# The product with G ahead of both banks of the z product instead of between them: a fused attention and FFN kernel on one core

## The chip, the cores and the metric

The kernel runs on one core of one Trainium2 chip. The metric is the device time of one execution in microseconds (us). TensorE is called PE, and its weight loads PEld; VectorE is DVE, ScalarE is ACT, GpSimd is POOL, and SP is the engine that issues most DMAs.

## The reference, cut to what matters

Eight sequences of 1024 rows and 128 channels go through a linear attention block and an FFN block, each with a residual and layer norms.

```python
q, k1, k2, v1, v2 = [x + x @ W.T + b for each of the five]      # split into 16 heads of 8
S1 = k1^T v1 / n ;  S2 = k2^T v2 / n                            # per head, 8x8
S12 = S1 * S2
out = q@S1*v2m*g1 + S12.sum(2)*g2 + q@S2*v1m*g3 + q@S12*g4      # v1m, v2m: means over the rows
a = (layernorm(out)*ln_g + ln_b) @ Wo.T + bo
x = layernorm(x + a)                                            # end of the attention block
h = relu(x @ w1[0] + b1[0]);  y = layernorm(x + h @ w2[0] + b2[0]) * gamma + beta   # only expert 0 counts
return layernorm(x + y)
```

Since k and v are linear in x, S1 and S2 of a sequence follow from the 128x128 Gram matrix G = x^T x (and the column sums of x). From G the kernel makes, once for each sequence, one matrix by which all rows of that sequence are multiplied.

## The kernel before

**Tiling.** The 8 sequences are cut into 16 groups of 512 rows, two to a sequence. A loop over steps n = -2 to 15 is written out on every engine; in a step, different engines stand at different groups. In step n, PE makes for group n+1 the product z (two PSUM banks, `z_ps0` and `z_ps1`, eight matmuls of 128x256 each), for group n the FFN's first layer (`up`, four blocks of three 128x512 matmuls) and second layer (`down`, 64 matmuls), turns x of group n+2, and turns x1 (the attention's result) of group n+1.

**The chain for a sequence.** Its parts run interleaved with the groups. `gram` makes G of sequence b (eight matmuls into a PSUM bank), and ACT copies it to SBUF as `G_sb[b]` and counts `G_out` up (`gram_out`, line 629). `gram_av` (line 1010) multiplies G by the weights of k and v into `prep_ps` and raises `ev_done`. DVE makes `E_sb` of it (line 806). `ak_e` (line 1048) multiplies E; DVE makes `S_sb`; POOL makes `M_sb`; `attention_matrix` and `centered` make the final matrix, which ACT and DVE copy to `PQ_hi` and `PQ_lo`. The z product of that sequence's groups uses them.

**Where in the steps.** `gram_av`, `ak_e`, `attention_matrix` and `centered` of sequence b = (n+2)/2 stand in the even steps n = 2, 4, 6, 8, 10 and 12 (`st.prep`), and in steps before the loop is in full run (-2 and -1, which the change leaves alone). `gram` of sequences 5, 6 and 7 stands at the end of steps 1, 3 and 5, that is, as the last of PE's work ahead of steps 2, 4 and 6: four matmuls, the turning of x1, and four matmuls. These three Gram matrices go into `prep_ps`, the bank into which `gram_av` writes as well.

**What sets the order.** Every engine runs its instructions in the order of the code; semaphores tie the engines. The waits that bear on the change:

- `gram_av(b)` waits for `G_out` at `min(8, b + 4)` (line 1014). For b = 2, 3, 4 (steps 2, 4, 6) that is ACT's copy of the Gram matrix 5, 6, 7, the one that PE has just ended; for b = 5, 6, 7 (steps 8, 10, 12) it is 8 again.
- `product` (line 1065) waits for `PQ_hi`, `PQ_lo` and `xT_lo`, which are made earlier, and raises `z_done` after each bank. Its `middle` is called after the first bank.
- ACT in step n: std of the previous group, then `squares` (line 589: each bank after its `z_done`), then the four relus, then others; at the step's end the copy of x1T, then that of G.
- DVE in step n: normalizes `y2n` of the previous group (line 742), then E (after `ev_done`, line 801), then statistics, then S (after `ak_e`).

Of the kernel before, what the change touches and what calls it, by code (L numbers as in the profile page):

```python
# [46 lines left out]
def build(nc, x, Wq, bq, Wk1, bk1, Wk2, bk2, Wv1, bv1, Wv2, bv2, g1, g2, g3, g4, ln_g, ln_b, Wo, bo,  # L47
# [11 lines left out]
    with ctx:  # L59
# [207 lines left out]
        def wait(eng, s, value):  # L267

            if isinstance(value, int) and value <= 0:
                return  # L270
            eng.wait_ge(s, value)
# [41 lines left out]
        def ev_bank(b):  # L313

            return up_ps[2] if b == 1 else prep_ps
# [629 lines left out]
        def _(pe):  # L945
            def mm(o, lhsT, rhs, start=True, stop=True):
                return pe.matmul(o, lhsT, rhs, start=start, stop=stop)  # L947

            def keep_warm(times):

                for _ in range(times):
                    mm(down_ps[:, 0:128], ident[:, :], ident[:, :])

            def turn_kv():
                pe.wait_ge(kv_loaded, 16 * 4)
                for i in range(4):
                    last = pe.transpose(kv_ps[:, i, :], w_raw[:, i, :], ident[:, :])
                last.then_inc(kv_turned, 1)

            def turn_o():  # L960
                pe.wait_ge(qo_loaded, 16 * 2)
                pe.transpose(down_ps[:, 0:128], w_raw[:, 4, :], ident[:, :]).then_inc(o_turned, 1)

            def turn_vectors():

                pe.wait_ge(vec_loaded, VECTORS)
                pe.transpose(vec_ps[:, 0:3], vec_rows[:, :], ident[0:3, 0:3])
                mm(vec_ps[:, 3:67], scale_row[:, :], g_row[:, :, :].rearrange("p i h -> p (i h)")).then_inc(vec_turned, 1)
# [14 lines left out]
            def gram(b, tiles):  # L983

                pe.wait_ge(x_loaded[b], 16)
                if b == 4:
                    pe.wait_ge(G_out, 3)
                if b >= EARLY:
                    pe.wait_ge(PQfix_out, b - EARLY + 2)
                for t in tiles:  # L990
                    last = mm(gram_bank(b)[:, 0:XW], X[:, b, t, 0:C], X[:, b, t, :],
                              start=(t == 0), stop=(t == SEQ_TILES - 1))
                if tiles[-1] == SEQ_TILES - 1:
                    last.then_inc(gram_done, 1)
# [15 lines left out]
            def gram_av(b):  # L1010

                if b >= 2:

                    wait(pe, G_out, min(BATCHES, b + 4))
                    if b == 5:
                        pe.wait_ge(rows_out, 2)
                    mm(prep_ps[:, 0:256], G_sb[:, b, 0:C], A_kv[:, 0:2, :].rearrange("p j c -> p (j c)")).then_inc(ev_done, 1)
                    return
                wait(pe, G_out, b + 1)
                mm(ev_bank(b)[:, 0:256], G_sb[:, b, 0:C], A_kv[:, 0:2, :].rearrange("p j c -> p (j c)"))  # L1020
                mm(ev_bank(b)[:, 256:512], G_sb[:, b, C:C + 1].to_broadcast([128, 128]),
                   A_kv[:, 1:3, :].rearrange("p j c -> p (j c)")).then_inc(ev_done, 1)
# [42 lines left out]
            def product(m, b, middle=None):  # L1065


                wait(pe, PQhi_out, b + 1)
                wait(pe, x1_out, m)
                wait(pe, xTlo_out, m + 1)  # L1070
                for t in range(TILES):
                    o = z_ps[t // 2][:, t % 2 * 256:t % 2 * 256 + 256]
                    part = slice(t * TILE, (t + 1) * TILE)
                    mm(o, xT_hi[:, part], PQ_hi[:, 0:256], start=True, stop=False)
                    mm(o, xT_lo[:, part], PQ_hi[:, 0:256], start=False, stop=False)
                    wait(pe, PQlo_out, b + 1)
                    mm(o, xT_hi[:, part], PQ_lo[:, :], start=False, stop=False)
                    wait(pe, PQfix_out, b + 1)
                    last = mm(o, spread64[:, :], PQ_hi[:, 256:512], start=False, stop=True)
                    if t % 2 == 1:  # L1080
                        last.then_inc(z_done, 1)
                    if t == 1 and middle is not None:
                        middle()

            def turn_x(m):

                b, g = m // SEQ_GROUPS, m % SEQ_GROUPS
                pe.wait_ge(x_loaded[b], 16)
                wait(pe, x1lo_out, m - 1)
                for t in range(TILES):  # L1090
                    last = pe.transpose(turn_ps[:, t * TILE:(t + 1) * TILE], X[:, b, g * TILES + t, 0:C], ident[:, :])  # L1091
                last.then_inc(xT_done, 1)

            def body(st):
                n, s = st.n, st.s
                if st.n == -2:
                    pe.wait_ge(consts, 1)
                    keep_warm(10)
                    pe.wait_ge(consts, 2)
                    gram(0, range(0, 4))  # L1100
                    turn_kv()
                    gram(0, range(4, SEQ_TILES))
                    turn_vectors()
                    pe.wait_ge(A_ready, 1)
                    gram_av(0)
                    turn_x(0)
                    turn_o()
                    turn_late()
                    ak_e(0)
                    output_rows()  # L1110
                    gram(1, range(SEQ_TILES))
                    attention_matrix(0)
                    centered(0)
                    return
                if st.n == -1:
                    gram_av(1)
                    gram(2, range(0, 3))
                    product(0, 0, lambda: ak_e(1))
                    turn_x(1)
                    gram(2, range(3, SEQ_TILES))  # L1120
                    gram(3, range(SEQ_TILES))
                    attention_matrix(1)
                    gram(4, range(0, 4))
                    centered(1)
                    turn_x1(0, True)
                    gram(4, range(4, SEQ_TILES))
                    return
                if st.nxt:
                    product(n + 1, st.seq(1), (lambda: gram_av(st.prepared())) if st.prep else None)
                if st.cur:  # L1130
                    up(n, 0)
                if st.prep:
                    ak_e(st.prepared())
                if st.v_set is not None:
                    v_rows(st.v_set)
                if st.cur:
                    up(n, 1)
                    up(n, 2)
                    up(n, 3)
                if st.nxt2:  # L1140
                    turn_x(n + 2)
                if st.cur:

                    wait(pe, y2n_out, n)
                    if n == 0:
                        pe.wait_ge(rows_out, 1)
                    for t in range(TILES):
                        to = last_ps[t // 2][:, t % 2 * C:(t % 2 + 1) * C] if st.last else down_ps[:, t * C:(t + 1) * C]
                        if t == 3 and st.nxt and not st.nxt2:
                            turn_x1(n + 1, False)  # L1150
                        if t == 2 and st.prep:
                            attention_matrix(st.prepared())
                        for k in range(FCH):
                            if t == 2 and k == 2 and st.prep:
                                centered(st.prepared())
                            if t == 0:
                                wait(pe, relu_out, n * FCH + (k + 1))
                            last = mm(to, hT[:, k, t * TILE:(t + 1) * TILE], w2_sb[:, k, :],
                                      start=(k == 0), stop=(k == FCH - 1))
                        if t == 1 and st.last:  # L1160
                            last.then_inc(down_done, 1)
                    last.then_inc(down_done, 1)
                if st.gram is not None:
                    gram(st.gram, range(0, SEQ_TILES // 2))
                    turn_x1(n + 1, True)
                    gram(st.gram, range(SEQ_TILES // 2, SEQ_TILES))
                elif st.nxt and st.nxt2:
                    turn_x1(n + 1, True)

            run_steps(body)  # L1170


# [23 lines left out]
```

## Time and profile before

| what | us |
|---|---|
| median of 3 runs | 208.41 (208.26 to 211.44) |
| the profiled execution | 208.6 |
| its span, first to last instruction | 206.9 |
| PE busy / PEld busy | 190.4 / 173.9 |
| DVE / POOL / ACT busy | 160.3 / 136.1 / 128.0 |

Between the span and the profiled execution's own time lie 1.7 us. The ends of matmuls are modelled, since they are pipelined: a stretch in which PE is busy all the time shows only that it never waits. The starts of matmuls and of weight loads are better to reckon with. Rows of the timeline read: start in us, duration in us, engine, line, operation, out<-in, shape, count; in brackets the idle time of the engine before it, and who ended it. One fp32 matmul stands as two instructions (x2).

### The profile page before, as it was taken

The page shows a single profiled execution, that of the slowest core. Times are in us where ns is not written, and L with a number is a line of the kernel's source. Part 1 is how long each engine was busy: PE and PEld are TensorE (multiplying, and loading weights), DVE is VectorE, ACT ScalarE, POOL GpSimd, SP SyncE. Part 2 cuts the span into 40 slices and gives each one's busy share as a digit, 9 for nine tenths or more (in the row PEclk, how much of TensorE's full clock was granted, in tenths as well). Part 3 has the DMA queues.
Part 4 walks back from the last instruction along what each step waited for, and adds up shares of the span by engine and source line. Part 5 has one row for each costly group of instructions (what it writes and reads, how often), then busy time and mean ns, then how long its engine had stood idle before and what let it go on. Part 6 is the DMA issues. An engine that isn't in the chain of part 4 may idle for free. (4 is left out here: it accounts for less than half of the span.)

```text
span 206.9 us, 4249 instructions
## 1 busy us (share of the span) xinstructions
PE 190.4 (92%) x1369; PEld 173.9 (84%) x1369; DVE 160.3 (77%) x474; ACT 128.0 (62%) x383; POOL 136.1 (66%) x177
## 2 busy tenths in 40 slices
PE   6859999999999999999999989998999899999920
PEld 6758997989898999999997979897989798988620
DVE  0265854987869887888879887989698969896895
ACT  0342438382759665975768675966596659785571
POOL 8804751466389838985696948884898489876230
PEclk9999999999999999999999999999999999999996
DMA  5999700200001100101011200110010001011012
GB/s 145 259 178 300 186 0 16 67 0 5 0 0 51 43 11 2 55 0 51 3 51 32 98 2 0 51 54 1 2 54 21 31 3 51 0 52 53 1 52 101
DMA packets 12992, 10.77 MB, mean 52 GB/s; under 512 B 829, under 2 KB 10826, under 8 KB 12970
## 3 DMA queue, kind: packets, MB, share of 16 engines
q1 hardware_dynamic: 11932, 9.31, 14.6%
q0 software_dynamic: 448, 0.92, 2.6%
q10 hardware_dynamic: 590, 0.26, 0.6%
q8 instruction: 11, 0.18, 0.4%
q14 instruction: 11, 0.09, 0.1%
HBM read 6.30 MB, written 4.20 MB: 51 GB/s over the span
## 5 line engine op out<-in xcount | busy, mean ns | idle before, releaser
L947 PE MATMUL down_ps<-w_sb,hT 128*128 128x128 f32 x496 | 61.0, 277 | 0.1
L947 PEld LDWEIGHTS down_ps<-w_sb,hT 128*128 128x128 f32 x496 | 58.4, 192 | 1.2 <-DVE y2n L742 0.4
L634 ACT ACTIVATE hT<-up_ps,cols 128x512 f32<-128x512 f32 x64 | 42.0, 682 | 5.8 <-PE up_ps L947 5.5
L617 ACT ACTIVATE res<-y,nb,rstd 128x128 f32<-128x128 f32 x60 | 24.7, 483 | 7.5 <-POOL nb L508 7.5
L546 POOL TENSOR_TENSOR x1b<-x,b_rows 128x512 f32<-128x512 f32 x16 | 20.5, 1283 | 10.9 <-DVE x L742 10.9
L947 PE MATMUL up_ps<-x1T_hi,w_hi 128*128 128x512 f32 x64 | 26.2, 409 | 0.5 <-ACT hT L634 0.5
L947 PE MATMUL up_ps<-x1T_lo,w_hi 128*128 128x512 f32 x64 | 25.4, 397 | 0.0
L947 PE MATMUL up_ps<-x1T_hi,w_lo 128*128 128x512 f32 x64 | 25.3, 395 | 0.0
L535 POOL TENSOR_TENSOR xu<-X,u_rows 128x512 f32<-128x512 f32 x16 | 19.0, 1188 | 5.6 <-DVE u_rows L733 5.6
L595 ACT ACTIVATE z_sq<-z_ps 128x128 f32<-128x128 f32 x64 | 16.8, 270 | 8.9 <-PE z_ps L947 8.9
L742 DVE TENSOR_SCALAR x<-z_ps,st,rstd 128x128 f32<-128x128 f32 x64 | 21.9, 403 | 0.1
L520 POOL TENSOR_TENSOR y2g<-y2n,gamma_rows 128x512 f32<-128x512 f32 x14 | 18.0, 1283 | 5.8 <-DVE y2n L742 5.8
L742 DVE TENSOR_SCALAR y2n<-down_ps,st,rstd 128x128 f32<-128x128 f32 x60 | 20.5, 403 | 0.5
L548 POOL TENSOR_TENSOR x1beta<-x,beta_rows 128x512 f32<-128x512 f32 x16 | 20.6, 1288 | 0.0
L947 PE MATMUL z_ps<-PQ_hi,xT_hi 128*128 128x256 f32 x64 | 20.6, 321 | 0.0
L842 DVE SCALAR_TENSOR_TENSOR z_ps<-z_ps,rstd,xu 128x128 f32<-128x128 f32 x64 | 18.1, 352 | 0.6
L524 POOL TENSOR_TENSOR y<-y2g,x1beta 128x512 f32<-128x512 f32 x14 | 17.8, 1274 | 1.1
L587 ACT ACTIVATE std<-st,eps_col 128x4 f32<-128x4 f32 x46 | 12.3, 295 | 9.3 <-DVE st L737 9.3
L947 PE MATMUL z_ps<-PQ_hi,xT_lo 128*128 128x256 f32 x64 | 18.0, 282 | 0.0
L947 PE MATMUL z_ps<-PQ_lo,xT_hi 128*128 128x256 f32 x64 | 17.9, 280 | 0.0
L947 PE MATMUL z_ps<-PQ_hi,spread 128*128 128x256 f32 x64 | 17.9, 280 | 0.0
L684 ACT ACTIVATE x1T_hi<-turn_ps 128x512 fp32r<-128x512 f32 x16 | 9.4, 589 | 11.0 <-PE turn_ps L1062 10.7
(157 smaller groups left out, 406.4 us busy)
## 6 DMA issues: line engine op xcount, KB each, us to landing
X<-in_L_attn_x SPq DMA_DIRECT2D x8, 512.0 KB, 9.4
out<-res SPq DMA_DIRECT2D x15, 256.0 KB, 2.0
V_all<-V_dram SPq DMA_DIRECT2D x6, 128.0 KB, 3.0
w_sb<-in_L_ffn_w POOLq DMA_DIRECT2D x2, 256.0 KB, 9.8
out<-res SPq DMA_DIRECT2D x2, 128.0 KB, 1.9
w_raw<-in_L_attn_Wv ACTq DMA_DIRECT2D x2, 64.0 KB, 2.8
w_raw<-in_L_attn_Wk SPq DMA_DIRECT2D x2, 64.0 KB, 4.1
bv_rows<-in_L_attn_bv ACTq DMA_DIRECT2D x2, 64.0 KB, 6.2
```

Source lines behind the costliest of these rows:

```text
L520: pool.tensor_tensor(y2g[:, :, :], y2n[:, :, :], rows(gamma_rows[:, :]), ALU.mult).then_inc(y2g_out, 1)
L524: pool.tensor_tensor(y3[(s - 1) % 2][:, :, :], y2g[:, :, :], x1beta[(s - 1) % 2][:, :, :], ALU.add).then_inc(y3_out, 1)
L535: pool.tensor_tensor(xu[s % 2][:, :, :], X[:, b, g * TILES:(g + 1) * TILES, 0:C], rows(u_rows[:, :]), ALU.add).then_inc(xu_out, 1)
L546: pool.tensor_tensor(x1b2[(s + 1) % 2][:, :, :], x1[:, :, :], rows(b2_rows[:, :]), ALU.add).then_inc(x1b2_out, 1)
L548: pool.tensor_tensor(x1beta[(s + 1) % 2][:, :, :], x1[:, :, :], rows(beta_rows[:, :]), ALU.add).then_inc(x1beta_out, 1)
L587: act.activation(dst[:, :], src, ACT.Sqrt, bias=eps_col[:, :], scale=scale).then_inc(done, 1)
L595: act.activation(z_sq[:, t, :], z_ps[t // 2][:, t % 2 * 256:t % 2 * 256 + C], ACT.Square, accum_out=z_sum[:, t:t + 1]).then_inc(sq_out, 1)
L617: last = act.activation(res[buf][:, t, :], y3[buf][:, t, :], ACT.Identity, scale=rstd4[:, t:t + 1], bias=nb4[:, t:t + 1])
L634: act.activation(hT[:, k, :], up_ps[k % len(up_ps)][:, :], ACT.Relu, bias=cols[:, 5 + k:6 + k]).then_inc(relu_out, 1)
L742: last = dve.tensor_scalar(dst[:, t, :], of_tile(t), st[:, t // 2, 3 * (t % 2) + 1:3 * (t % 2) + 2], rstd[:, t:t + 1], ALU.subtract, ALU.mult)
L842: last = dve.scalar_tensor_tensor(out=y1_tile(t), in0=y1_tile(t), scalar=rstd1[:, t:t + 1], in1=xu[(s + 1) % 2][:, t, :], op0=ALU.mult, op ...
L947: return pe.matmul(o, lhsT, rhs, start=start, stop=stop)
```

## The change

In the even steps from 2 to 12, `gram_av` is called ahead of `product`, no longer from inside it after the first bank. Nothing else changes; `gram_av` keeps its wait.

```diff
+                if st.prep:
+                    gram_av(st.prepared())
                 if st.nxt:
-                    product(n + 1, st.seq(1), (lambda: gram_av(st.prepared())) if st.prep else None)
+                    product(n + 1, st.seq(1))
                 if st.cur:
                     up(n, 0)
```

PE at the start of step 2, before: the last four matmuls of the Gram matrix of sequence 5, then the first bank of z, then the product with G, then the second bank. In brackets are the semaphores that an instruction waits for.

```order
L947 MATMUL prep_ps<-X 128x130 x3
L947 MATMUL z_ps<-PQ_hi,xT_hi 128x256 [waits xTlo_out,x1_out,PQhi_out]
L947 MATMUL z_ps<-PQ_hi,xT_lo 128x256
L947 MATMUL z_ps<-PQ_lo,xT_hi 128x256 [waits PQlo_out]
L947 MATMUL z_ps<-PQ_hi,spread 128x256 [waits PQfix_out]
...
L947 MATMUL prep_ps<-A_kv,G_sb 128x256 [waits G_out]
L947 MATMUL z_ps<-PQ_hi,xT_hi 128x256
```

The same place now:

```order
L947 MATMUL prep_ps<-X 128x130 x3
L947 MATMUL prep_ps<-A_kv,G_sb 128x256 [waits G_out]
L947 MATMUL z_ps<-PQ_hi,xT_hi 128x256 [waits xTlo_out,x1_out,PQhi_out]
L947 MATMUL z_ps<-PQ_hi,xT_lo 128x256
L947 MATMUL z_ps<-PQ_lo,xT_hi 128x256 [waits PQlo_out]
```

The product with G, and with it the wait for ACT's copy, now stands right behind the Gram matrix; eight z matmuls stood between them before. Steps 4 and 6 read the same.

PE at the start of step 8, now. No Gram matrix stands ahead of it, but the turning of x1. Before, the first eight z matmuls stood between the first two kinds of rows here.

```order
L1062 MATMUL turn_ps<-ident,x 128x128 x3
L947 MATMUL prep_ps<-A_kv,G_sb 128x256 [waits rows_out,G_out]
L947 MATMUL z_ps<-PQ_hi,xT_hi 128x256 [waits xTlo_out,x1_out,PQhi_out]
L947 MATMUL z_ps<-PQ_hi,xT_lo 128x256
L947 MATMUL z_ps<-PQ_lo,xT_hi 128x256 [waits PQlo_out]
```

Here `G_out` has counted to 8 some 20 us before, and `rows_out` (DVE's reading of `prep_ps` in step 7) belongs to step 8 alone; steps 10 and 12 have only `G_out`. DVE, ACT, POOL and SP keep their order.

## Rows read from the trace of the kernel before

**Rows 1.** The page: span, busy time of each engine, granted clock by fortieths of the span.

```profile
span 206.9 us, 4249 instructions
PE 190.4 (92%) x1369; PEld 173.9 (84%) x1369; DVE 160.3 (77%) x474; ACT 128.0 (62%) x383; POOL 136.1 (66%) x177
PEclk9999999999999999999999999999999999999996
```

**Rows 2.** Windows: width, busy us of PE, PEld, DVE, ACT, POOL; clock, DMA.

```profile
50.00:116.00 66.00, 66.00 (x487) 61.16 (x486) 54.84 (x163) 46.46 (x141) 47.87 (x60) 1.00 0.08 27
116.00:180.00 64.00, 62.23 (x451) 57.03 (x449) 55.31 (x165) 45.91 (x138) 49.59 (x60) 1.00 0.07 26
```

**Rows 3.** Timeline of PE, PEld and ACT at the start of step 2.

```profile
49.45 1.06 PE L947 MATMUL prep_ps<-X 128*128 128x130 f32 x8
...
50.23 0.19 PEld L947 LDWEIGHTS z_ps<-PQ_hi,xT_hi 128*128 128x128 f32 x1
50.26 0.36 PE L947 MATMUL z_ps<-PQ_hi,xT_hi 128*128 128x256 f32 x1
...
50.54 0.28 ACT L629 ACTIVATE G_sb<-prep_ps 128x130 f32<-128x130 f32 x1 [0.30 <-PE prep_ps L947]
...
51.28 0.60 PE L947 MATMUL prep_ps<-A_kv,G_sb 128*128 128x256 f32 x2
...
52.66 0.40 PE L947 MATMUL up_ps<-x1T_hi,w_hi 128*128 128x512 f32 x1
```

**Rows 4.** The same timeline at the start of steps 4 and 6.

```profile
72.58 0.19 PEld L947 LDWEIGHTS z_ps<-PQ_hi,xT_hi 128*128 128x128 f32 x1
...
72.88 0.28 ACT L629 ACTIVATE G_sb<-prep_ps 128x130 f32<-128x130 f32 x1 [0.30 <-PE prep_ps L947]
...
94.92 0.19 PEld L947 LDWEIGHTS z_ps<-PQ_hi,xT_hi 128*128 128x128 f32 x1
...
95.23 0.28 ACT L629 ACTIVATE G_sb<-prep_ps 128x130 f32<-128x130 f32 x1 [0.30 <-PE prep_ps L947]
```

**Rows 5.** Step 8: DVE up to E; then PE around the product with E.

```profile
118.25 1.37 DVE L742 TENSOR_SCALAR y2n<-down_ps,st,rstd 128x128 f32<-128x128 f32 x4
119.53 0.47 DVE L806 SCALAR_TENSOR_TENSOR E_sb<-bv_rows,G_sb,prep_ps 128x256 f32<-128x256 f32 x1
...
119.07 0.40 PE L947 MATMUL up_ps<-x1T_lo,w_hi 128*128 128x512 f32 x1
120.06 0.71 PE L947 MATMUL prep_ps<-E_sb,A_kv 128*128 128x128 f32 x4 [0.59 <-DVE E_sb L806]
120.53 0.48 PE L947 MATMUL up_ps<-x1T_hi,w_hi 128*128 128x512 f32 x1
```

**Rows 6.** Step 2: the same places, E and the product with it.

```profile
52.54 0.47 DVE L806 SCALAR_TENSOR_TENSOR E_sb<-bv_rows,G_sb,prep_ps 128x256 f32<-128x256 f32 x1
...
53.12 0.40 PE L947 MATMUL up_ps<-x1T_lo,w_hi 128*128 128x512 f32 x1
53.36 0.61 PE L947 MATMUL prep_ps<-E_sb,A_kv 128*128 128x128 f32 x4
53.72 0.48 PE L947 MATMUL up_ps<-x1T_hi,w_hi 128*128 128x512 f32 x1
```

**Rows 7.** Step 8: product with G, second bank's end, ACT's squares, DVE's wait ahead.

```profile
116.04 0.70 DVE L786 TENSOR_TENSOR down_ps<-down_ps,x1b 128x512 f32<-128x512 f32 x1 [0.63 <-PE down_ps L947]
117.23 0.59 PE L947 MATMUL prep_ps<-A_kv,G_sb 128*128 128x256 f32 x2
117.78 0.26 ACT L595 ACTIVATE z_sq<-z_ps 128x128 f32<-128x128 f32 x1
118.81 0.28 ACT L595 ACTIVATE z_sq<-z_ps 128x128 f32<-128x128 f32 x1 [0.43 <-PE z_ps L947]
```

**Rows 8.** Timeline of PE in step 3, without a product with G: first z, first `up`.

```profile
61.67 0.36 PE L947 MATMUL z_ps<-PQ_hi,xT_hi 128*128 128x256 f32 x1
...
63.64 0.40 PE L947 MATMUL up_ps<-x1T_hi,w_hi 128*128 128x512 f32 x1
```

## The prediction

> **What bounds the kernel now.** I read the page first: PE is busy for 190.4 of 206.9 us, more than any other engine, at full clock in all fortieths but the last [rows 1]. That is an average, so I then cut the span into windows at the starts of steps. From 50 to 116, which is steps 2 to 7, PE is busy for 66.00 of 66.00 us [rows 2]: it waits for nobody, and a delay put into its stream has nothing to hide in. From 116 to 180, the steps from 8 on, 1.77 us are missing [rows 2], and the timeline shows where. In step 8 PE's product with E starts at 120.06 after an idle 0.59, released by DVE's E, which ran from 119.53 to 120.00 [rows 5]; three such holes, in steps 8, 10 and 12, make the 1.77. In step 2 the same product follows without a hole, at 53.36, E having ended at 53.01 [rows 6]. So steps 2 to 7 are bound by PE's own stream, and in steps 8, 10 and 12 DVE's way to E adds some tenths. The change has no instruction behind step 12.
>
> **The change, part by part.** Nothing is added or taken out. One fp32 product of 128x256 moves ahead of eight z matmuls, six times. Its own work costs PE the same in either place; only the order of waits and of releases changes.
>
> *Steps 2, 4 and 6: the wait that comes to the front.* Before, the z product starts right behind the Gram matrix: its first weight load is at 50.23 and its first matmul at 50.26, the Gram matmuls being there from 49.45 to 50.51 [rows 3]. ACT copies that Gram matrix out from 50.54 to 50.82, and had idled 0.30 us for it, so the copy cannot come sooner [rows 3]. The product with G, which waits for that copy, came at 51.28: it found the copy done, since eight z matmuls lay ahead of it. They are the cover, and the change takes it away. From the end of a release to PE's start I take 0.06 us, which is what the one visible wait shows: E ends at 120.00, PE starts at 120.06 [rows 5]. So G's product would start at 50.82 + 0.06 = 50.88, where a z matmul started at 50.26. The order of the rest is the same seventeen products up to the `up` at 52.66, only with G first, so the whole block is late by 50.88 - 50.26 = 0.62 us. In steps 4 and 6 the copies start 0.30 and 0.31 us behind z's first weight load, against 50.54 - 50.23 = 0.31 in step 2 [rows 3, 4]: the same price. Behind the waiting product on PE stand both z banks, `up` and the product with E, so ACT's squares and DVE's S are late by as much; E itself is not, because DVE reaches it at 52.54 in any case.
>
> How sure is 0.62? The start of a pipeline after a real wait may be dearer or cheaper than in a running stream. The product with E shows both bounds. Counted from its own start to the next `up` it took 0.47 us after the wait, and 0.36 in the running stream [rows 5, 6]: dearer by 0.11. On the other side, from the `up` matmul ahead to the `up` matmul behind, the wait cost (120.53 - 119.07) - (53.72 - 53.12) = 0.86 us, though PE's start of the product lay 0.99 - 0.24 = 0.75 late; the part that one sees as a hole was 0.59. If only the visible hole counted, G would cost 50.88 - 50.51 = 0.37. That is the floor, 0.37 + 0.11 = 0.48 with the restart, and the ceiling is 0.62 + 0.11 = 0.73. I take 0.62, because in the E case the cost came out near the difference of starts (0.75 against 0.86), and not near the hole.
>
> *Where the delay goes.* There is no slack for it in steps 2 to 7. In step 8 DVE waits 0.63 us for PE's `down` before it goes on [rows 7], so DVE's way to E, and with it the hole in steps 8, 10 and 12, moves along with PE. The three delays add up.
>
> *Steps 8, 10 and 12.* `G_out` is long at 8, so nothing new is waited for. The product with G comes earlier by eight z matmuls, about 1.0 us (in step 2 they take 50.26 to 51.28 [rows 3]), and the first z bank later by what G costs PE: first z to first `up` is 2.40 us with G and 1.97 without it [rows 3, 8], so 0.43 us. Both I cost at nothing. For the earlier end: E needs it, but DVE reaches E only at 119.53, directly after `y2n`, which began at 118.25; G's product ended at 117.82 already before [rows 5, 7]. For the later first bank: ACT takes its squares at 117.78 and then waits 0.43 us for the second bank, up to 118.81 [rows 7]. The second bank ends when it did, and that wait covers the first one's delay. Were that cover gone, std of that group would be late by at most 0.43 us, three times 1.3 us. In steps 2, 4 and 6 the same holds on top of the delay already counted.
>
> *The sum.* 3 x 0.62 = 1.86 us, with bounds 3 x 0.48 = 1.4 and 3 x 0.73 = 2.2. Against the profiled execution: 208.6 + 1.9 = 210.5 us. The median of the three runs lies 0.2 us lower, at 208.4, so as a median I say 210.3 us, 0.9% above before; by the bounds 209.8 to 210.6.
>
> **The rivals.**
>
> *Faster: E comes sooner.* If DVE did wait for the product with G in steps 8, 10 and 12, G's earlier end would take up to 0.86 us (what the wait for E costs PE) out of each: 210.3 - 2.6 = 207.7. It decides once E's start is set by G's end; the trace has 119.53 - 117.82 = 1.7 us between them, filled with `y2n` [rows 5, 7]. Chance 0.04.
>
> *No difference: the delay is swallowed.* PE's wait would have to fall into a wait that is there already, or a later one shrink by as much: 208.4. For it speaks that ACT and POOL have idle time everywhere. Against it: PE has no wait in steps 2 to 7, and after step 7 it is PE that DVE waits for [rows 2, 7]. Chance 0.08.
>
> *Slower by more: the clock.* Three more holes in PE's stream could let its clock fall from 2.4 to 1.2 GHz. The rows: the granted clock stays at 1.00 in the window from 116 with its three holes of 0.59 us [rows 2], and leaves full speed only in the last fortieth of the span [rows 1]. The Trainium skill, page "TensorE: Matmul & The Clock Gate", section "HAM oscillation — how this bites in real kernels", says that idle gaps in the stream of matmuls can bring the clock back down, again at each turn of a loop; this trace, with clock 1.00 over its holes, does not show it. At half clock a us of matmuls takes two, so over 2% is passed once more than (4.2 - 1.9) = 2.3 us of full-speed work fell into slow stretches, 0.8 us behind each stall; a whole z block of 2.4 us (50.26 to 52.66) at half clock three times would give 210.3 + 7.2 = 217.5. The new holes would be no longer than those that leave the clock alone. Chance 0.04.
>
> **How the numbers follow.** The forecast, three stalls of about 0.6 us that add up, has 0.84; the rivals have 0.04, 0.08 and 0.04. The forecast's time is 210.3. Its bounds 209.8 to 210.6, widened by 0.3% (0.6 us) to each side for what runs of one kernel differ, make 209.2 to 211.2, and a part of one stall swallowed takes the low end to 209.0. The other cases lie outside, with 0.16 in all. Over 2% either way, about what a measurement of this kernel can tell from no change, begins below 204.2 and above 212.6. The forecast, the faster rival and the swallowed delay all lie between: 0.95, when I keep 0.01 back for a gain of a kind that no row here shows. Slower has the clock's 0.04.
>
> **What would show it.** In the changed kernel's trace, at the starts of steps 2, 4 and 6 PE should show a hole of some 0.4 us ahead of the product with G, released by ACT's copy of G, three times, and nowhere else a new one. The way from step 2 to step 4, and so on to step 8, should be 0.6 us longer each, that from step 8 on as long as before, and the holes ahead of the product with E in steps 8, 10 and 12 still 0.59 us. I am wrong if these last shrink (the faster rival), if the windows of steps 2 to 7 keep their length although the holes are there (swallowed), or if the granted clock leaves 1.00 before the last window.

## The result, and the profile after

| | us |
|---|---|
| before, median of 4 runs | 208.33 (207.92 to 211.44) |
| after, median of 4 runs | 210.94 (209.45 to 211.61) |
| ratio, 95% interval | 1.0107 (1.0058 to 1.0156) |
| span of the profiled execution, before / after | 206.9 / 207.7 |

The changed kernel is about 1% slower, 2.2 us by the ratio, with an interval from 1.2 to 3.2. That interval is wide for a reason that has nothing to do with the change: single times of most kernels here lie in two groups about 2 us apart (after: 209.45 and 210.31 against 211.58 and 211.61), and in the profiled executions that difference arises in the first 20 us, as the last section shows. The start also shifts whole profiles against each other: ACT's copy of the sixth Gram matrix, the last thing ahead of step 2, begins at 50.54 in the profile of before [rows 3] and at 49.48 in that of after. So below I compare inside the trace, by two ways: *way 1* from that copy's start to PE's turning of x1 ahead of step 8, and *way 2* from there to the turning ahead of step 14, which spans steps 8 to 13.

The timeline of the changed kernel at the start of step 2, PE and ACT and PE's weight loads, answers to [rows 3].

```profile
48.38 1.06 PE L947 MATMUL prep_ps<-X 128*128 128x130 f32 x8
49.48 0.28 ACT L629 ACTIVATE G_sb<-prep_ps 128x130 f32<-128x130 f32 x1 [0.30 <-PE prep_ps L947]
49.81 0.30 PEld L947 LDWEIGHTS prep_ps<-A_kv,G_sb 128*128 128x128 f32 x2 [0.56 <-ACT G_sb L629]
49.81 0.70 PE L947 MATMUL prep_ps<-A_kv,G_sb 128*128 128x256 f32 x2 [0.37 <-ACT G_sb L629]
...
50.16 0.47 PE L947 MATMUL z_ps<-PQ_hi,xT_hi 128*128 128x256 f32 x1
...
52.23 0.40 PE L947 MATMUL up_ps<-x1T_hi,w_hi 128*128 128x512 f32 x1
```

Counted from the start of the last four Gram matmuls, the first `up` came at 52.66 - 49.45 = 3.21 us before [rows 3] and comes at 52.23 - 48.38 = 3.85 now: 0.64 later. ACT's copy is no later (1.10 behind against 1.09), and PE now waits for it with a visible hole of 0.37 us. The same hole stands in steps 4 and 6, where the rows answer to [rows 4]:

```profile
72.77 0.70 PE L947 MATMUL prep_ps<-A_kv,G_sb 128*128 128x256 f32 x2 [0.37 <-ACT G_sb L629]
...
95.75 0.70 PE L947 MATMUL prep_ps<-A_kv,G_sb 128*128 128x256 f32 x2 [0.37 <-ACT G_sb L629]
...
120.90 0.71 PE L947 MATMUL prep_ps<-E_sb,A_kv 128*128 128x128 f32 x4 [0.60 <-DVE E_sb L806]
```

The last row is step 8: the hole ahead of the product with E is 0.60 us, as it was 0.59 [rows 5]. The windows of the changed kernel (width, then busy time of PE, PEld, DVE, ACT, POOL; clock; DMA) answer to [rows 2].

```profile
50.00:116.00 66.00, 65.26 (x474) 60.03 (x474) 53.90 (x162) 44.94 (x136) 46.03 (x57) 1.00 0.08 27
116.00:180.00 64.00, 62.20 (x450) 56.99 (x449) 55.04 (x165) 46.23 (x138) 49.59 (x61) 1.00 0.07 26
```

From 50 to 116 PE was busy throughout before; now 0.74 us are missing, the two holes of 0.37 in steps 4 and 6 (that of step 2 lies ahead of 50). The second window misses 1.80 us, against 1.77. The clock is at 1.00 in both, the higher level of 2.4 GHz. Way 1 ends with these rows, the turning of x1 ahead of step 8, first before, then after:

```profile
115.84 0.60 PE L1062 MATMUL turn_ps<-ident,x 128*128 128x128 f32 x4
```

```profile
116.67 0.60 PE L1062 MATMUL turn_ps<-ident,x 128*128 128x128 f32 x4
```

So way 1 is 115.84 - 50.54 = 65.30 us before and 116.67 - 49.48 = 67.19 after: 1.89 longer. Way 2 ends with the same turning ahead of step 14, again first before, then after:

```profile
180.05 0.60 PE L1062 MATMUL turn_ps<-ident,x 128*128 128x128 f32 x4
```

```profile
180.90 0.60 PE L1062 MATMUL turn_ps<-ident,x 128*128 128x128 f32 x4
```

Way 2 is 180.05 - 115.84 = 64.21 us before and 180.90 - 116.67 = 64.23 after: nothing.

### The profile page after: what moved, and what is told of

The parts are those of the page before. It is cut to its first block and busy times, and to the rows that moved or that the text cites. A ratio compares the mean times of both kernels' runs of the same rounds, so it can differ in the third digit from the quotient of the medians.

```text
span 207.7 us, 4249 instructions
## 1 busy us (share of the span) xinstructions
PE 191.9 (92%) x1369; PEld 174.7 (84%) x1369; DVE 160.4 (77%) x474; ACT 128.5 (62%) x383; POOL 136.0 (65%) x177
## 5 line engine op out<-in xcount | busy, mean ns | idle before, releaser
L947 PE MATMUL z_ps<-PQ_hi,xT_hi 128*128 128x256 f32 x64 | 20.0, 313 | 0.0
L368 POOL TENSOR_TENSOR S<-S_sb 128x128 f32<-128x128 f32 x7 | 3.2, 459 | 21.4 <-DVE S_sb L351 21.4
```

## The experiments

The two ways and the times of all kernels, in us. The time is the median, or the single run; the ratio is to the kernel before.

| kernel | way 1 | way 2 | time | ratio, 95% |
|---|---|---|---|---|
| before | 65.30 | 64.21 | 208.33 | |
| after | 67.19 | 64.23 | 210.94 | 1.0107 (1.0058 to 1.0156) |
| e1_only_early | 67.18 | 64.23 | 210.39 | 1.0066 (1.0023 to 1.0110) |
| e2_only_late | 65.28 | 64.21 | 209.89 | 1.0028 (0.9987 to 1.0069) |
| e8_only_late_again | 65.29 | 64.22 | 208.31 | 1.0019 (0.9988 to 1.0050) |
| e3_other_bank | 65.28 | 64.22 | 208.48 | 0.9976 (0.9939 to 1.0014) |
| e4_one_tile | 65.78 | 64.25 | 208.57, one run | |
| e7_copy_twice | 67.46 | 64.20 | 212.06, one run | |
| e5_e_first | 65.30 | 61.65 | 205.73 | 0.9870 (0.9838 to 0.9901) |
| e6_e_first_g_first | 65.29 | 61.63 | 206.49 | 0.9892 (0.9849 to 0.9936) |
| e9_fill_start | 65.29 | 61.63 | 205.93 | 0.9847 (0.9797 to 0.9897) |

**Half of the change: steps 2, 4 and 6 alone.** The edit, against the kernel before:

```diff
+                first = st.prep and n < 8
+                if first:
+                    gram_av(st.prepared())
                 if st.nxt:
-                    product(n + 1, st.seq(1), (lambda: gram_av(st.prepared())) if st.prep else None)
+                    product(n + 1, st.seq(1), (lambda: gram_av(st.prepared())) if st.prep and not first else None)
```

> The product with G stands ahead of both banks in steps 2, 4 and 6 only; steps 8, 10 and 12 are as before. The way from the start of ACT's copy of the sixth Gram matrix (end of step 1) to PE's turning of x1 ahead of step 8 is 65.30 us in the kernel before and 67.19 in the changed one. Theory (the uncovered wait for that copy costs 0.62 us in each of these three steps): 67.2 us, three holes of 0.37 us ahead of the product with G, and the same time as the changed kernel, 1.9 us above before. Rival (the cost lies with the six moves as such, by the order of kinds of matmuls on PE): half of the change, about 1.0 us above before.

Way 1 starts and ends with these rows:

```profile
50.07 0.28 ACT L629 ACTIVATE G_sb<-prep_ps 128x130 f32<-128x130 f32 x1 [0.30 <-PE prep_ps L947]
...
117.25 0.60 PE L1062 MATMUL turn_ps<-ident,x 128*128 128x128 f32 x4
```

It is 67.18 us, that of the whole change, and the time lies 1.4 us above before by the ratio (0.5 to 2.3). All of the loss is in these three steps.

**The other half: steps 8, 10 and 12 alone.** The same edit with `n >= 8`.

> The product with G stands ahead of both banks in steps 8, 10 and 12 only, where no copy is waited for. Theory: the way defined for the run above stays at 65.3 us, the holes ahead of the product with E stay at 0.59 us, and the time is that of before within 0.2 us. Rival (E comes sooner): the holes shrink and the time falls by up to 2.6 us. Rival (the six moves as such cost): about 1.0 us above before.

> The kernel with the early product with G in steps 8, 10 and 12 only, timed once more with more executions, since its single times had fallen into two heaps 2 us apart in other shares than those of before. Theory (the order costs nothing there): the lower heap is at 207.9 to 208.6, as before, and the shares of the two heaps are those of before, ratio 1.000 within its interval. Rival (it makes the upper heap likelier): 7 in 10 again at 209.6 and above.

Way 1 and way 2 are those of before in both, and the holes ahead of the product with E are still there (row of the first of the two kernels):

```profile
119.33 0.71 PE L947 MATMUL prep_ps<-E_sb,A_kv 128*128 128x128 f32 x4 [0.59 <-DVE E_sb L806]
```

The first measurement of this kernel did not settle its time: 7 of its 10 single times lay in the upper group, against 8 of 25 of before. Of twelve more, 4 lay there, against 4 of 17 of before, and their median is 208.31. Both together are 11 of 22, against 12 of 42: these counts neither show nor exclude that the move makes the upper group likelier. In the traces, though, the two groups have parted by 20 us, about 95 us ahead of the first step that this kernel changes. Inside the trace the move costs nothing and brings nothing in the late steps, and E does not come sooner.

**The wait's cause taken away: another bank for the Gram matrix.** The order on PE is that of the change in all six steps. Sequences 5, 6 and 7 put their Gram matrix into the third bank of `up`, so that `gram_av` in steps 2, 4 and 6 waits for the copy of the Gram matrix before that one (sequence 4, 5 or 6), made two steps earlier, and the third block of `up` waits for the new copy instead. The edit, against the changed kernel:

```diff
-            return {1: up_ps[2], 2: up_ps[0], 3: up_ps[1], 4: up_ps[0]}.get(b, prep_ps)
+            return {1: up_ps[2], 2: up_ps[0], 3: up_ps[1], 4: up_ps[0], 5: up_ps[2], 6: up_ps[2], 7: up_ps[2]}.get(b, prep_ps)
...
-                    pe.wait_ge(PQfix_out, b - EARLY + 2)
+                    pe.wait_ge(relu_out, (2 * (b - EARLY) + 1) * FCH + 3)
...
+                if k == 2 and n in (2, 4, 6):
+                    pe.wait_ge(G_out, EARLY + n // 2)
...
-                    wait(pe, G_out, min(BATCHES, b + 4))
+                    wait(pe, G_out, min(BATCHES, b + 3))
+                    if b < 5:
+                        pe.wait_ge(PQfix_out, b)
```

> The changed order in all six steps, but the Gram matrices of sequences 5, 6 and 7 go into the third bank of up in place of the bank that the product with G writes. So that product has no copy to wait for; the third block of up waits for it instead, over 2 us of matmuls later. Theory (the wait is the whole cost): no hole ahead of the product with G, the way from the copy to step 8 falls back to 65.3 us, and the time is that of before within 0.2 us. Rival (the place on PE costs by itself): it stays near 67.2 us, the time 1.9 us above before.

The timeline of this kernel at the start of step 2 shows PE and ACT:

```profile
49.32 0.83 PE L947 MATMUL up_ps<-X 128*128 128x130 f32 x6
...
49.99 0.59 PE L947 MATMUL prep_ps<-A_kv,G_sb 128*128 128x256 f32 x2
50.19 0.28 ACT L629 ACTIVATE G_sb<-up_ps 128x130 f32<-128x130 f32 x1 [0.30 <-PE up_ps L947]
...
50.23 0.47 PE L947 MATMUL z_ps<-PQ_hi,xT_hi 128*128 128x256 f32 x1
```

The product with G starts at 49.99, before ACT has begun the copy, and PE has no hole. Way 1 ends with this row:

```profile
115.47 0.60 PE L1066 MATMUL turn_ps<-ident,x 128*128 128x128 f32 x4
```

It is 65.28 us, as before the change. The place at the front is free; only the wait that stood behind the reuse of `prep_ps` cost.

**A part of the cover.** The kernel before, with the product with G behind the first of z's four tiles in place of the second, in all six steps.

> The product with G stands behind the first of the four tiles of z, so four z matmuls of 0.12 us each (0.47 us) cover part of the 0.62 us that the copy needs. Theory: a rest of 0.15 us in each of steps 2, 4 and 6, so the way from the copy to step 8 is 65.3 + 0.45 = 65.8 us. Rival (a wait at the front of a stream costs something fixed, whatever its length, by the restart of PE's pipeline): 0.5 us or more in each step, 66.8 us or more.

PE and ACT at the start of step 2 in this kernel, and the end of way 1:

```profile
49.70 0.36 PE L947 MATMUL z_ps<-PQ_hi,xT_hi 128*128 128x256 f32 x1
...
49.98 0.28 ACT L629 ACTIVATE G_sb<-prep_ps 128x130 f32<-128x130 f32 x1 [0.30 <-PE prep_ps L947]
...
50.32 0.70 PE L947 MATMUL prep_ps<-A_kv,G_sb 128*128 128x256 f32 x2
...
115.76 0.60 PE L1062 MATMUL turn_ps<-ident,x 128*128 128x128 f32 x4
```

Way 1 is 65.78 us: 0.16 in each step. The product with G starts 0.06 us behind the copy's end, at 50.32; four z matmuls of 0.47 us from 49.70 on would have let it start at 50.17, which is 0.15 sooner. The trace shows no hole ahead of it, and the loss is there all the same. The price of the wait is what the z matmuls in front of it leave uncovered, and a wait has no fixed cost of its own here.

**More of the wait.** The changed kernel, with one more copy on ACT ahead of the one that counts.

```diff
+                if b >= EARLY:
+                    act.activation(spare[:, :], gram_bank(b)[:, 0:XW], ACT.Copy)
                 act.activation(G_sb[:, b, :], gram_bank(b)[:, 0:XW], ACT.Copy).then_inc(G_out, 1)
```

> The changed kernel, with one more ACT copy of the same bank (into a buffer that nobody reads) ahead of each of the three copies that count. On ACT one such copy follows another after about 0.18 us (its 0.28 us overlap the next). Theory (PE waits for exactly that copy, and each 0.1 us of it goes into the time): the holes grow from 0.37 to 0.55 us, and the way from the first of the copies' starts to step 8 by 2 x 0.18 and the shift of the copy itself, so that from the end of the sixth Gram matrix to step 8 it is 0.54 us longer than in the changed kernel. Rival (PE is released by something else, the copy being its last mark only): no growth.

PE and ACT at the start of step 2, in this kernel:

```profile
50.57 1.06 PE L950 MATMUL prep_ps<-X 128*128 128x130 f32 x8
51.84 0.27 ACT L632 ACTIVATE G_sb<-prep_ps 128x130 f32<-128x130 f32 x1
...
52.17 0.70 PE L950 MATMUL prep_ps<-A_kv,G_sb 128*128 128x256 f32 x2 [0.54 <-ACT G_sb L632]
```

The hole grows from 0.37 to 0.54 us. Counted from the last Gram matmuls, step 8 is reached after 119.30 - 50.57 = 68.73 us, against 116.67 - 48.38 = 68.29: 0.44 us more, or 0.15 a step, a little under the 0.54 that was expected. PE is released by that copy and by nothing else. With the changed kernel itself, the last two runs give the price for three lengths of the uncovered wait: 0.16, 0.63 and 0.78 us a step.

**What the product with G could not mend: E's place on DVE.** The holes in steps 8, 10 and 12 belong to DVE's order, in which four instructions of `y2n` (1.37 us) stand ahead of E. This kernel has PE's order of before. `e_out` is the instruction of line 806 with its waits; `s_out`, which makes S, moves along and then stands directly behind `y2n`.

```diff
                     wait(dve, std3_out, n)
                     dve.reciprocal(rstd3[:, :], std3[:, :]).then_inc(r3_out, 1)
+                    early = st.prep and n >= 8
+                    if early:
+                        e_out(st.prepared())
                     wait(dve, r3_out, n)
                     wait(dve, y2g_out, n - 1)
                     normalize(y2n, y2_tile, st3, rstd3, y2n_out)
-                if st.prep:
+                    if early:
+                        s_out(dve, st.prepared())
+                if st.prep and n < 8:
...
-                if st.prep and st.n != -2:
+                if st.prep and st.n != -2 and n < 8:
                     s_out(dve, st.prepared())
```

> The order of before on PE; on DVE, in steps 8, 10 and 12 alone, E is made ahead of y2n, and S directly behind y2n. If DVE's place for E makes the holes of 0.59 us ahead of the product with E (what one costs PE was reckoned at 0.86 us from the trace of before): the holes vanish, and the way from PE's turning of x1 ahead of step 8 to that ahead of the last steps (115.84 to 180.05, 64.2 us) shortens by up to 2.6 us, to 61.6; time 205.8. Rival (a wait takes its place, POOL's M for the next product being ready only 0.34 us ahead of PE there): half of it or less, 62.9 us and more, time 207.1 and more.

Its timeline in step 8, DVE, then PE:

```profile
117.34 0.45 DVE L796 SCALAR_TENSOR_TENSOR E_sb<-bv_rows,G_sb,prep_ps 128x256 f32<-128x256 f32 x1
117.71 1.36 DVE L742 TENSOR_SCALAR y2n<-down_ps,st,rstd 128x128 f32<-128x128 f32 x4
...
118.52 0.60 PE L956 MATMUL prep_ps<-E_sb,A_kv 128*128 128x128 f32 x4
```

E ends at 117.79, PE takes it at 118.52 without a hole, and no other has come: PE is busy for the whole of the window over steps 8 to 13.

```profile
116.00:177.00 61.00, 61.00 (x447) 56.81 (x446) 54.16 (x165) 45.95 (x138) 49.20 (x61) 1.00 0.08 27
```

```profile
115.05 0.60 PE L1071 MATMUL turn_ps<-ident,x 128*128 128x128 f32 x4
...
176.70 0.60 PE L1071 MATMUL turn_ps<-ident,x 128*128 128x128 f32 x4
```

Way 2, between these two rows, is 61.65 us, 2.56 shorter, and the time 205.73, 1.3% below before. It beats both kernels. E and S moved together, and the run does not part them; the holes that are gone are those ahead of the product with E.

**The same with the product with G in front, in the late steps.**

> As the run above, and the product with G ahead of both banks in steps 8, 10 and 12 (not in 2, 4 and 6). If DVE then waits for the product with G (it ends at 117.8 in the order of before, E could start at about 118.2), this order helps by at most 0.1 to 0.3 us in each step; if not, the same as the run above, 205.8.

Way 2 is 61.63 us, the same within 0.02. Even with E moved ahead, the product with G is in time where it stood.

**The start.** Seven small matmuls in PE's holes between 11 and 14 us, on top of E's new place; they compute nothing that is used.

> The kernel with E ahead of y2n, and seven small matmuls (128x128 of the identity, into a bank that is not in use) in the holes that PE has between 11 and 14 us, where it waits for transfers. In three of the profiles so far the granted clock fell to its lower level at 13.6 to 14.3 us and rose again 3.4 us later, and those executions reached step 2 some 2 us later. If the holes of PE are what lets the clock fall: no single time in the upper group, that is, all between 205.2 and 206.3 us. If it is something else: upper times of 207 us and above in 2 to 4 of 10, as before.

All 6 single times lie between 205.70 and 206.19, while 4 of 11 of before, measured beside it, lie at 209.9 and above. That alone does not show the holes to be the cause: with a third of executions in the upper group six in a row below it would come by chance about once in ten times (0.67 to the sixth is 0.09), only two of the eight executions of the two kernels with E ahead and no added matmuls lay in the upper group, and the added matmuls left a hole of 1.01 us ahead of 12.42, where the longest holes in the three profiles whose clock fell (last section) are 0.65, 0.79 and 1.10 us. It is not settled. The median is no better than without them.

## Why the prediction was right

*What bounds the kernel.* That steps 2 to 7 have no slack held: what went into PE's stream there came out at the end in full. Way 1 grew by 1.89 us, and the three holes are the only new ones.

*The price of the wait.* Predicted were 0.62 us a step, as the difference between the start that the product with G would have (50.88) and the start that z had (50.26). Measured are 1.89 / 3 = 0.63. The parts hold one by one: ACT's copy keeps its place behind the Gram matrix; PE starts 49.81 - 49.76 = 0.05 us behind the copy's end (0.06 was taken); and from the product with G to the first `up` the block takes 52.23 - 49.81 = 2.42 us, against 2.40 from z to `up` before [rows 3], so the restart of PE cost 0.02 and neither of the bounds of 0.48 and 0.73 was touched. The visible hole is 0.37 us, the very number that I had worked out for it and then not used as the price. The choice between the two was the point at which the prediction could have gone to 1.1 us instead of 1.9, and the difference of starts was the right measure.

*Steps 8, 10 and 12.* Costed at nothing, measured at nothing: way 2 is 64.21, 64.23, 64.21 and 64.22 with and without the move. The rival in which E comes sooner fell with the runs that move G in the late steps alone: the hole stays at 0.59 to 0.60 us while the product with G starts 0.44 us behind the turning of x1 (115.55 - 115.11), against 1.39 (117.23 - 115.84) before. The first z bank's delay was covered as well: in that kernel std of the group stands 3.62 us behind the turning, against 3.63 before.

*The clock.* It stayed at 1.00 over all holes in the body of the kernel, those of 0.37 and of 0.54 us too, so the slower rival did not come about. The Trainium skill, page "TensorE: Matmul & The Clock Gate", section "HAM oscillation — how this bites in real kernels", describes a clock that falls in the wait for a transfer at each turn of a loop. A fall is seen here too, but a single one, at 13.6 to 14.3 us, and executions of the kernel before have the same low mean clock, so it is no effect of the change (last section).

*The sum.* As a median I said 210.3; it is 210.94, inside the range. By the ways the mechanism is worth 1.89 us against 1.86. The rest of the 2.6 between the two medians goes with the start: two of the four runs of after lie in the upper group, and one of the four of before. That the median stayed inside the range is in part luck: with a third run in the upper group it would have been 211.6, above 211.2. It is the ways, not the median, that bear the prediction out.

## What to carry to other kernels

A wait costs what the work in front of it does not cover: when something is moved forward on a saturated engine, look not at its own work but at who made its input last, and how many matmuls stood between. The price is then the difference of two starts, that of the moved instruction after its release and that of the one it displaces, not the hole that the trace will show. And where the producer is late by its own order, as DVE was with E here, moving the producer's producer did nothing; the order on the engine that is late is what had to change.

## What the runs showed of the hardware that was not expected

The visible hole is a poor price in both directions of reading: 0.37 us seen stood for 0.63 us lost, no hole at all for 0.16 us, and 0.59 us seen ahead of the product with E for 2.56 / 3 = 0.85 us gained when it was closed (the prediction had worked out 0.86 for that one). Ends of matmuls are modelled, and the hole begins only at such an end.

In some executions TensorE's clock falls once in the start. In three of the eleven profiles (those of e6, e7 and e8) the granted clock went to 1.2 GHz at 13.6 to 14.3 us and was back at 2.4 GHz by 17.0 to 17.7, and these three begin the copy ahead of step 2 at 51.84 to 52.09 us, while the other eight begin it at 49.48 to 50.70. The windows of one of them (the kernel e8) show it, with PE busy for 4.22 of the 6.00 us ahead of it:

```profile
8.00:14.00 6.00, 4.22 (x29) 3.38 (x28) 3.16 (x13) 2.10 (x7) 2.37 (x3) 1.00 0.98 246
14.00:22.00 8.00, 7.54 (x44) 7.28 (x45) 4.02 (x12) 1.43 (x4) 2.31 (x2) 0.79 1.07 283
```

In the profile of before the same stretch has the full clock, though PE was busy for less, 3.85 us:

```profile
8.00:14.00 6.00, 3.85 (x25) 3.00 (x25) 3.04 (x12) 2.09 (x7) 2.33 (x3) 1.00 1.08 196
14.00:22.00 8.00, 7.47 (x55) 7.04 (x56) 5.64 (x15) 2.06 (x8) 3.16 (x3) 1.00 1.06 279
```

So the busy share alone does not tell which execution will lose its clock. What the fall costs shows in the same sixteen matmul instructions, one Gram matrix, first before, then in the kernel e8:

```profile
14.53 1.95 PE L947 MATMUL up_ps<-X 128*128 128x130 f32 x16
```

```profile
14.54 3.48 PE L947 MATMUL up_ps<-X 128*128 128x130 f32 x16
```

The record also has the mean granted clock of every timed execution, and it goes with the groups. Of the 53 of before that were timed beside the experiments, the 16 at 209.3 us and above have 0.975 to 0.983 (mean 0.980), and the 37 below have 0.984 to 0.992 (mean 0.988). One fall of 3.4 us to half the clock lowers the mean over 207 us by 0.5 x 3.4 / 207 = 0.008, which is that difference. That fits one such fall in each execution of the upper group. At what time it came in the executions whose profile was not kept, and what sets it off, is not shown.
